# LSTM scan on eight cores: semaphore counts carried by matmuls and vector operations instead of separate event instructions

**Profiler page.** The page is one execution under the profiler, slowest core; times in us unless marked ns, Lnnn a source line. Parts: engine busy times, 40 slices in busy tenths (PEclk is TensorE's granted clock), DMA queues, the critical chain, the costliest instruction groups (busy, mean ns, idle before and its releaser), DMA issues. The chain is left out here.

```text
span 4377.7 us, 254281 instructions; the slowest of 8 cores (4350.0 to 4377.7 us)
## 1 busy us (share of the span) xinstructions
PE 3959.9 (90%) x103768; PEld 3205.7 (73%) x103768; DVE 3410.3 (78%) x16971; ACT 2070.8 (47%) x7797; POOL 1699.8 (39%) x9033
## 2 busy tenths in 40 slices
PE   3666999969899999999999999999999999999735
PEld 1233343339899999999999999999999999985413
DVE  3345887826399999999999999999999999984437
ACT  1332565648644444444444444444444444443215
POOL 0000000000155555555555555555555555550003
PEclk6687998989999999999999999999999999999866
DMA  3139343345300000000000000000000000002020
GB/s 69 33 98 186 51 72 60 52 152 199 116 15 8 8 8 15 8 8 8 15 8 8 8 15 8 8 8 15 8 8 8 11 12 8 7 1 78 14 75 12
DMA packets 146356, 164.37 MB, mean 38 GB/s; under 512 B 22194, under 2 KB 131898, under 8 KB 144954
## 3 DMA queue, kind: packets, MB, share of 16 engines
q1 hardware_dynamic: 144826, 152.37, 14.0%
q0 software_dynamic: 1152, 8.39, 0.6%
HBM read 103.05 MB, written 57.43 MB: 37 GB/s over the span
## 5 line engine op out<-in xcount | busy, mean ns | idle before, releaser
L2100 PE MATMUL lstm_z_ps<-lstm_w_mv,lstm_h_st 128*32 128x256 f16 x47936 | 1728.6, 273 | 13.1 <-PEq L2096 10.4
L2107 PE MATMUL lstm_z_ps<-lstm_w_mv,lstm_h_st 128*32 128x256 f16 x47936 | 1730.7, 273 | 0.0
L2187 DVE STREAM_TRANSPOSE lstm_zt<-lstm_z_ps 128x192 f32<-128x192 f32 (+1 forms) x4494 | 1392.4, 310 | 151.2 <-PE lstm_z_ps L2107 144.5
L2100 PEld LDWEIGHTS lstm_z_ps<-lstm_w_mv,lstm_h_st 128*32 128x32 f16 x47936 | 1247.5, 96 | 222.3 <-issue 201.8
L2107 PEld LDWEIGHTS lstm_z_ps<-lstm_w_mv,lstm_h_st 128*32 128x32 f16 x47936 | 1334.1, 97 | 2.0
L2191 DVE TENSOR_REDUCE lstm_z<-lstm_zt 128x18 f32<-128x54 f32 (+3 forms) x4494 | 865.7, 193 | 51.4
L2163 ACT ACTIVATE lstm_gates<-lstm_z 128x18 f32<-128x18 f32 x2247 | 487.1, 217 | 747.7 <-DVE lstm_z L2191 747.7
L2133 POOL TENSOR_TENSOR lstm_h_st<-lstm_hist,lstm_h_st 128x6 f16<-128x6 f32 x2246 | 499.8, 223 | 588.3 <-PEq L2096 587.9
L2167 ACT ACTIVATE lstm_o<-lstm_z 128x6 f32<-128x6 f32 x2247 | 465.7, 207 | 454.2 <-DVE lstm_z L2191 236.8
L2171 ACT ACTIVATE lstm_tc<-lstm_gates 128x6 f32<-128x6 f32 x2247 | 466.1, 207 | 229.2 <-DVE lstm_gates L2217 167.0
L2122 POOL TENSOR_TENSOR lstm_o_scaled<-lstm_o,lstm_o_scale 128x6 f32<-128x6 f32 x2247 | 446.4, 199 | 311.0 <-ACT lstm_o L2167 251.3
(11 more groups left out here) (231 smaller groups left out, 2455.4 us busy)
## 6 DMA issues: line engine op xcount, KB each, us to landing
lstm_xw<-scratch_xw SPq DMA_DIRECT2D x60, 384.0 KB, 4.0
scratch_xw<-xw_x SPq DMA_DIRECT2D x24, 748.0 KB, 3.6
atte_q<-scratch_atte_q SPq DMA_DIRECT2D x96, 93.6 KB
atte_k<-scratch_atte_k SPq DMA_DIRECT2D x96, 93.6 KB
xw_raw<-in_wh POOLq DMA_DIRECT2D x8, 1024.0 KB, 7.4
scratch_xw<-xw_x SPq DMA_DIRECT2D x8, 752.0 KB, 4.4
scratch_atte_v<-attep_v SPq DMA_DIRECT2D x20, 256.0 KB, 8.9
atte_v<-scratch_atte_v SPq DMA_DIRECT2D x16, 320.0 KB
```

The costliest lines, as they stand in the source:

```text
L2100: nc.tensor.matmul(z_ps[g][32 * tile:32 * tile + 32, 0:GATE_COLS * 32], hi_alone(g, c, k), w_mv[:, d, e, k, tile, 1], start=(c == 0 and k ...
L2107: mm = nc.tensor.matmul(z_ps[g][32 * tile:32 * tile + 32, 0:GATE_COLS * 32], lo_then_hi(g, c, k), w_mv[:, d, e, k, tile, 0], start=False, ...
L2187: return nc.vector.transpose(zt[g][:, j % 2, m0:m1, 0:PARTS_IN * SLOT], z_ps[g][:, m0 * 32:m1 * 32])
```

**Timings so far.**

| | before |
|---|---|
| time, median of 3 runs | 4389.79 us (4386.81 to 4391.99) |
| profiled execution, its own time | 4379.83 us |
| its span, slowest core (all cores) | 4377.7 us (4350.0 to 4377.7) |
| TensorE matmul, busy | 3959.9 us (90%) |
| VectorE, busy | 3410.3 us (78%) |
| ScalarE, busy | 2070.8 us (47%) |
| GpSimd, busy | 1699.8 us (39%) |
| the scan's two matmul lines, busy | 1728.6 and 1730.7 us |
| the scan's transpose, busy | 1392.4 us, x4494 |
| granted TensorE clock in the scan | 1.00 |

**Reference program.**

```python
def _lstm_dir(x, Wi, Wh, b):
    bsz = x.shape[0]
    h0 = jnp.zeros((bsz, Wh.shape[0]), x.dtype)

    def step(carry, xt):
        h, c = carry
        zg = xt @ Wi + h @ Wh + b
        i, f, g, o = jnp.split(zg, 4, axis=-1)
        c = jax.nn.sigmoid(f) * c + jax.nn.sigmoid(i) * jnp.tanh(g)
        h = jax.nn.sigmoid(o) * jnp.tanh(c)
        return ((h, c), h)
    _, hs = lax.scan(step, (h0, h0), jnp.swapaxes(x, 0, 1))
    return jnp.swapaxes(hs, 0, 1)
...
        hf = _lstm_dir(h, wif, whf, bf)
        hb = _lstm_dir(h[:, ::-1], wibk, whbk, bbk)[:, ::-1]
        mem = jnp.concatenate([hf, hb], axis=-1)
```

**Change tried.** TensorE's count-downs of the high and the low semaphores move from instructions of their own to the second matmul of the pass. VectorE counts the high semaphore up by one. GpSimd no longer waits for that semaphore or counts it down: it waits for the result of the VectorE operation that follows the high part in VectorE's order. In the last step no high and low parts are written; for group C the count that starts the loop moves into the first step.

```diff
@@ -2093,19 +2093,21 @@
             with nc.tensor.Fori(0, T):
                 for g, chains in enumerate(GROUPS):
                     pe.wait_ge(hi_done[g], 1)
-                    nc.tensor.sem_inc(hi_done[g], -1)
                     for c, (d, e) in enumerate(chains):
                         for k in range(2):
                             for tile in range(4):
-                                nc.tensor.matmul(z_ps[g][32 * tile:32 * tile + 32, 0:GATE_COLS * 32], hi_alone(g, c, k),
-                                                 w_mv[:, d, e, k, tile, 1], start=(c == 0 and k == 0), stop=False)
+                                mm = nc.tensor.matmul(z_ps[g][32 * tile:32 * tile + 32, 0:GATE_COLS * 32], hi_alone(g, c, k),
+                                                      w_mv[:, d, e, k, tile, 1], start=(c == 0 and k == 0), stop=False)
+                                if (c, k, tile) == (0, 0, 1):
+                                    mm.then_inc(hi_done[g], -1)
                     pe.wait_ge(lo_done[g], 1)
-                    nc.tensor.sem_inc(lo_done[g], -1)
                     for c, (d, e) in enumerate(chains):
                         for k in range(2):
                             for tile in range(4):
                                 mm = nc.tensor.matmul(z_ps[g][32 * tile:32 * tile + 32, 0:GATE_COLS * 32], lo_then_hi(g, c, k),
                                                       w_mv[:, d, e, k, tile, 0], start=False, stop=(c == N[g] - 1 and k == 1))
+                                if (c, k, tile) == (0, 0, 1):
+                                    mm.then_inc(lo_done[g], -1)
                     mm.then_inc(z_ready[g], 1)
 
         @block.gpsimd
@@ -2127,8 +2129,8 @@
                 nc.gpsimd.tensor_tensor(now(g, j), o, tc, ALU.mult).then_inc(now_done[g], 1)
 
             def low(g, j):
-                pool.wait_ge(hi_done[g], 1)
-                nc.gpsimd.sem_inc(hi_done[g], -1)
+                after_high, count = ((z_done[B_], j + 1), (prod_done[C], j + 1), (zo_done[A], j + 2))[g]
+                pool.wait_ge(after_high, count)
                 pool.wait_ge(now_done[g], j + 1)
                 nc.gpsimd.tensor_tensor(columns(g, 0), now(g, j), columns(g, 1), ALU.subtract).then_inc(lo_done[g], 1)
 
@@ -2143,12 +2145,14 @@
                 if j and j + 1 < T:
                     put(C, j + 1)
                 keep(A, j)
-                low(A, j)
+                if j + 1 < T:
+                    low(A, j)
                 if j + 2 < T:
                     put(A, j + 2)
                 out_factor(B_, j)
                 keep(B_, j)
-                low(B_, j)
+                if j + 1 < T:
+                    low(B_, j)
                 if j + 2 < T:
                     put(B_, j + 2)
                 out_factor(C, j)
@@ -2220,7 +2224,7 @@
             def high(g, j):
                 o, tc = factors(g)
                 dve.wait_ge(h_factors[g], 2 * j + 2)
-                nc.vector.tensor_tensor(columns(g, 1), o, tc, ALU.mult).then_inc(hi_done[g], 2 if j + 1 < T else 1)
+                nc.vector.tensor_tensor(columns(g, 1), o, tc, ALU.mult).then_inc(hi_done[g], 1)
 
             for g, chains in enumerate(GROUPS):
                 nc.vector.memset(h_st[g][:], 0.0).then_inc(zeroed, 1)
@@ -2231,7 +2235,8 @@
             dve.wait_ge(scale_kept, 2 * E)
             dve.wait_ge(zeroed, 2 * len(N))
             for g in range(len(N)):
-                nc.vector.sem_inc(hi_done[g], 1)
+                if g != C:
+                    nc.vector.sem_inc(hi_done[g], 1)
                 nc.vector.sem_inc(lo_done[g], 1)
             for g in range(len(N)):
                 dve.wait_ge(xw_put[g], 1)
@@ -2241,11 +2246,14 @@
                 out_turn(A, j)
                 if j:
                     high(C, j - 1)
+                else:
+                    nc.vector.sem_inc(hi_done[C], 1)
                 out_total(A, j)
                 products(A, j)
                 cell(A, j)
                 gate_turn(B_, j)
-                high(A, j)
+                if j + 1 < T:
+                    high(A, j)
                 gate_total(B_, j)
                 out_turn(B_, j)
                 out_total(B_, j)
@@ -2254,11 +2262,11 @@
                 cell(B_, j)
                 gate_total(C, j)
                 out_turn(C, j)
-                high(B_, j)
+                if j + 1 < T:
+                    high(B_, j)
                 products(C, j)
                 out_total(C, j)
                 cell(C, j)
-            high(C, T - 1)
 
 
 def audio_tower(nc, a, out):
```

**Outcome.** Run time went down by 3.0%.

| | before | after |
|---|---|---|
| time, median | 4390.89 us | 4266.37 us |
| ratio, with its 95% interval | | 0.9698 (0.9671 to 0.9725) |
| profiled execution, its own time | 4379.83 us | 4258.73 us |
| its span, slowest core | 4377.7 us | 4256.7 us |

The change made the kernel 3.0% faster by the ratio (the medians alone give 0.972, inside its interval), where 0.9% was forecast. The profiled executions agree: the span fell by 121 us.

A forecast was written before the change was run, and what follows sets the result against it. The loop through group B was taken to bound each 3.68 us scan step. Removing TensorE's 0.051 us event in 749 steps saves 38 us from 4390.89 us, forecast as 4350 us, range 4324 to 4374.

The forecast's parts named there:

- The loop that sets the step: LSTM scan: the loop through group B sets the 3.68 us step; each other wait has room.
- What the change removes: Group B's path: only TensorE's separate count-down event goes, 0.051 us x 749 = 38 us; VectorE works without a wait.
- The price of TensorE's event: TensorE's queue, between B's high part and its load: the event costs 0.051 us of the 0.12 us there.
- the 0.07 us behind the event: Before TensorE's load of B's high part: if this stretch shrinks too, a little more gain comes.
- The other events: TensorE's two other high-part and three low-part events run while the array still has work, so they count for nothing.
- Room on both engines: VectorE and TensorE each keep over 0.1 us idle a step; nothing new binds before 0.05 us is collected.
- GpSimd's new wait: GpSimd's low part of B waits for one more VectorE operation instead of an event; 0.29 us of room holds that.
- The way to the other side: Semaphore updates amid TensorE's matmuls hold up the array: 0.08 us on B's path, 22 us more, 4412 us; slower 0.05.

**Why the prediction was wrong: one of the two instructions on the path was not seen, and the other was priced too low.**

The main cause of the gain, 124.5 us in the time and 134.7 us in the scan, is the removal of two instructions a step on the path of group B: VectorE's separate wait ahead of the high part of its state, and TensorE's separate count-down behind it. Put back for group B alone, the two lengthened the changed kernel's step from 3.499 to 3.683 us, and the kernel took 1.0021 (0.9989 to 1.0053) of the time before the change. About 0.06 us of that 0.18 could be had only because the same two instructions of group A went too.

- **The loop that sets the step: right.** The prediction held that the high part of B, TensorE's two passes over B, the turn of B (VectorE's transpose of B's sums) and VectorE's row of operations back to the high part form the loop that sets the 3.68 us. The runs bear it out: what was put back on this loop alone lengthened the step by 0.099, 0.088 and, together, 0.184 us.
- **What the change removes: the failed step.** The prediction took VectorE to work without a wait from the turn of B to the next high part, 1.77 us, counted only TensorE's event, and put the changed count on VectorE, one instead of two, at nothing without a word. In the trace before, each high part was preceded on VectorE's sequencer by an event instruction (line 2222, 21 ns), and the high part of B began 0.10 us after the tanh it waited for. It also began just where the transpose ahead of it ended, so VectorE looked busy throughout. With a count of one that instruction is gone: the high part begins 0.03 us after the tanh and 0.08 us before that transpose ends. The count by two put back for B alone brought the separate wait back, and cost 0.099 us a step, more than half of the gain. The Trainium skill, "Trainium Kernel Development and Optimization", Key Constraints, says that compute semaphores must increment by 1; here an increment by 2 ran, but its instruction no longer carried its own wait. The page "Perfetto Trace Analysis" of the Trainium skill, Identifying Dependency Chains, says that event instructions may be inserted ahead of an instruction that waits on several engines; the trace shows one ahead of a high part whose source has a single wait.
- **Two parts make up the 0.099 us.** The wait is about 0.07 us. The other 0.026 us is the high part itself, 215 ns instead of 189. With the wait, the high part starts 25 ns after GpSimd's operation on the same inputs; without it, 45 ns ahead of it. Started late, it ends 38 ns after GpSimd's operation, and so does the high part of A, whether it starts 24 ns after GpSimd's (219 ns long, with A's two instructions put back) or 89 ns after (150 ns long, with TensorE's event for B put back); started 98 ns or more after it, it takes its own 145. So VectorE's operation is held until GpSimd's has ended. The Trainium skill, "SBUF — State Buffer", section "SBUF: two separate sides", says that a VectorE operation with two inputs in this memory and a GpSimd operation that reads it share a port pair, and that whichever starts first keeps the other out fully. The late starts fit that. The early one doesn't: 45 ns ahead of GpSimd's operation the high part still took 189 ns, GpSimd's was no longer than elsewhere (201), and where the two started within 2 ns of each other they took 145 and 202. What holds the early one is open, and no run took GpSimd's operation away.
- **The price of TensorE's event: too low.** The prediction counted its duration, 0.051 us. The event put back for B alone cost 0.088 us a step: 62 ns more between the high part and the weight load, and 25 to 29 ns more between load and matmul. The prediction's remark that a little more might come from the 0.07 us behind the event pointed the right way, without a price.
- **The other events: free beside B's, but A's not in the shorter step.** The prediction held that the remaining ones ran while the array had work. For those of group C and of the low parts this is so: put back together with VectorE's separate wait for C, they cost 0.003 us. TensorE's event for the high part of A, and VectorE's separate wait ahead of that high part, were free only as long as the step was 3.68 us. In the short step the two matter: put back for A alone they cost 0.059 us, since A's high part is then no longer in time for the end of C's pass. How that divides between the two was not run.
- **Room on both engines: used up.** The prediction gave VectorE and TensorE over 0.1 us of idle in a step each, enough for a gain of 0.05. The gain was 0.18, and TensorE's gap of 0.19 us ahead of B's matmuls went with it. Now every pass starts as the one before ends, at 0.65 to 0.66 us for 24 matmuls and 0.44 for 16, which is 3.50 us, the whole step. In the changed kernel B's first matmul follows its load by 6 ns and the pass before without a gap. By this count a still shorter loop would gain next to nothing; no run tried one.
- **GpSimd's new wait: right, no cost.** After the change GpSimd's low part of B starts 0.25 us after the high part has ended and is done 0.14 us before its load (2501.17 and 2501.31). With both instructions back for B and GpSimd's new wait kept, the time was that of before.
- **The way to the other side did not come.** It was that a semaphore update in the middle of a row of matmuls holds the array up. The low pass of A takes 655 ns from its first matmul to the next pass both with the update and with the event put back in its stead. The Trainium skill, "TensorE: Matmul & The Clock Gate", section "The cost: per-tile semaphore tail", has updates by every tile's matmul serialize, at 26 ns each; a single one in mid-pass shows nothing of that in these traces.

**What to carry to other kernels.**

Whether an instruction carries its own wait can hang on how it counts: here VectorE's carried its one wait with a count of one, and had a separate instruction for it with a count of two. So look on the sequencers' rows for event instructions of the lines on the critical loop, on every engine that the diff touches, before pricing a change of semaphores. Here a count of two instead of one cost 0.099 us a step, more than the separate count-down that the change was read as removing. Price an event by what it puts between the end of the producer and the start of the consumer (0.09 us on TensorE), not by its own duration (0.051 us). Operations that stand back to back don't show that nothing waits. And check what stands next in line: group A's two instructions, free before, cost 0.06 us once the loop was shorter.

**What the runs showed of the hardware.**

- A VectorE instruction with a single wait and an increment of 2 had its wait in a separate 21 ns event instruction; it started 102 ns after its releaser's end, against 32 ns with an increment of 1 and no such event.
- With the wait in the weight load, TensorE's first matmul after a pause started 55 ns after the end of VectorE's instruction (53 to the load, 2 to the matmul); with the event in between, 146 ns (115 and 31). The event's own record is 51 ns.
- A VectorE operation of 145 ns ended 37 to 39 ns after a GpSimd operation on the same two inputs where it started 24 to 89 ns after it: it took 215 to 219 ns from 25 ns after, 150 from 89. It took 186 to 190 where it started 45 ns before it, and 145 where the two started within 2 ns of each other. GpSimd's took 200 to 204 ns each time.
